# Row maxima of a cross attention in blocks of 128 query rows that cross the units, seven blocks a batch instead of eight

### What does this kernel compute?

```python
def _mha(x, y, ...):                       # x: 56 rows of 128, y: 1500 rows of 64
    xn, yn = _ln(x, lnx_g, lnx_b), _ln(y, lny_g, lny_b)
    q = jnp.einsum('bsc,hcd->bhsd', xn, wq)
    k = jnp.einsum('btc,hcd->bhtd', yn, wk)
    v = jnp.einsum('btc,hcd->bhtd', yn, wv)
    a = jax.nn.softmax(jnp.einsum('bhsd,bhtd->bhst', q, k) * D ** (-0.5), axis=-1)
    o = jnp.einsum('bhst,bhtd->bhsd', a, v)
    ...
```

### Which lines change?

For the first cross attention (FoldedLayer) the 896 query rows of a batch are cut into seven blocks of 128. Unit 0 and unit 2 find the maxima of four blocks, the last of which reaches 64 rows into the next unit; units 1 and 3 find three. The number of maxima in each step follows. Since the fourth block of unit 0 reaches into the third chunk of queries, this chunk's matmuls are put ahead of the third block on TensorE, and its first batch's subtraction ahead of the third block's reduction on VectorE. The second cross attention (StackedLayer) keeps its blocks.

```diff
     def pe_max(self, pe, n):
-        w, i = 1 + n // UNIT_MAX, n % UNIT_MAX
+        w, i = self.max_of(n)
...
-        nc.tensor.matmul(K.ps[0:BR, self.MAX_BANKS[n % len(self.MAX_BANKS)], 0:KC], rows, keys, start=True, stop=True
+        nc.tensor.matmul(K.ps[0:self.layer.BLOCK, self.MAX_BANKS[n % len(self.MAX_BANKS)], 0:KC], rows, keys, start=True, stop=True
                          ).then_inc(self.mx_mm, 1)
...
     def act_max_rows(self, act, w):
-        for b in range(NBLK):
-            nc.scalar.mul(self.layer.max_rows(w)[:, BR * b:BR * b + BR], K.ps[0:NBLK, self.ROW_BANK, 0:BR],
-                          K.minus_block[0:NBLK, b:b + 1]).then_inc(self.row_done, 1)
+        n, rows = len(self.layer.BLOCKS[w]), self.layer.BLOCK
+        for b, at in enumerate(self.layer.BLOCKS[w]):
+            nc.scalar.mul(self.layer.rows_tile()[0:n, at:at + rows], K.ps[0:n, self.ROW_BANK, 0:rows],
+                          K.minus_block[0:n, b:b + 1]).then_inc(self.row_done, 1)
...
 class FoldedLayer:
-    MAX_FIRST, MAX_AT = 3, ((1, 1, 1, 1), (1, 1, 1, 1), (1, 1, 1, 1))
+    BLOCK = 128
+    BLOCKS = [[NB * UC * (w // 2) + 128 * b for b in (range(4, 7) if w % 2 else range(4))] for w in range(UNITS)]
+    FEW, MANY = ((1, 1, 0, 1), (1, 0, 1, 1), (1, 1, 0, 1)), ((1, 1, 1, 1), (1, 1, 1, 1), (1, 1, 1, 1))
+    MAX_FIRST, MAX_AT = 3, (FEW, MANY, FEW, FEW)
...
     def max_ready(self, w, b):
-        return [(self.ql_done, NB * (b // 2) + 1 if w == 0 else NB * HEADS // 4)] + [self.high_ready] * self.unit(w)[0]
+        if w == 0:
+            chunk = (self.BLOCKS[0][b] + self.BLOCK - 1) // (4 * SQ)
+            return [(self.ql_done, NB * chunk + 1)]
+        return [(self.ql_done, NB * HEADS // 4)] + [self.high_ready] * self.unit(w)[0]
...
     def max_operands(self, w, b, k):
         u, _ = self.unit(w)
-        c = UC * w + BR * b
-        return self.K.Q[:, c:c + BR], self.K.YH[:, KEYS * u + KC * k:KEYS * u + KC * k + KC]
+        c = self.BLOCKS[w][b]
+        return self.K.Q[:, c:c + self.BLOCK], self.K.YH[:, KEYS * u + KC * k:KEYS * u + KC * k + KC]
...
             xa0.pe_first_max(pe, 0)
             xa0.pe_first_max(pe, 1)
+            xl0.pe_queries(pe, 2)
             pe.wait_ge(xl0.ql_done, 2 * NB)
             xa0.pe_first_max(pe, 2)
-            xl0.pe_queries(pe, 2)
             xl0.pe_queries(pe, 3)
             xa0.pe_first_max(pe, 3)
...
             xl0.dve_queries(dve, 0)
             xl0.dve_queries(dve, 1)
-            for b in range(NBLK):
-                xa0.dve_first_max(dve, b)
-            xl0.dve_queries(dve, 2)
+            xa0.dve_first_max(dve, 0)
+            xa0.dve_first_max(dve, 1)
+            xl0.dve_queries(dve, 2, range(1))
+            xa0.dve_first_max(dve, 2)
+            xa0.dve_first_max(dve, 3)
+            xl0.dve_queries(dve, 2, range(1, NB))
             xl0.dve_queries(dve, 3)
```

More of the change, by code:

```diff
@@ L33 @@
 NBLK = UC // BR
-UNIT_MAX = NBLK * NKC
 STEP_T = 4
@@ L656, in pe_first_max, with max_count, row_count, max_of @@
             rows, keys = self.layer.max_operands(0, b, k)
-            last = nc.tensor.matmul(K.ps[0:BR, self.FIRST_BANKS[n % 2] + k, 0:KC], rows, keys, start=True, stop=True)
+            last = nc.tensor.matmul(K.ps[0:self.layer.BLOCK, self.FIRST_BANKS[n % 2] + k, 0:KC], rows, keys, start=True, stop=True)
         last.then_inc(self.first_mm, 1)
+    def max_count(self, w):
+        return NKC * sum(len(b) for b in self.layer.BLOCKS[1:w])
+    def row_count(self, w):
+        return sum(len(b) for b in self.layer.BLOCKS[0:w])
+    def max_of(self, n):
+        w = next(w for w in range(1, UNITS) if n < self.max_count(w + 1))
+        return w, n - self.max_count(w)
     def maxima(self, w, k, i):
-        done = self.layer.MAX_FIRST + UNIT_MAX * w + sum(sum(n) for n in self.layer.MAX_AT[:k]) + sum(self.layer.MAX_AT[k][:i])
-        return range(done, min(done + self.layer.MAX_AT[k][i], UNIT_MAX * (UNITS - 1)))
+        at = [n for v in range(UNITS) for step in self.layer.MAX_AT[v] for n in step]
+        slot = STEP_T * (UNIT_STEPS * w + k) + i
+        done = self.layer.MAX_FIRST + sum(at[:slot])
+        return range(done, min(done + at[slot], self.max_count(UNITS)))
     def pe_max(self, pe, n):
         nc, K = self.K.nc, self.K
-        w, i = 1 + n // UNIT_MAX, n % UNIT_MAX
+        w, i = self.max_of(n)
         b, k = divmod(i, NKC)
@@ L684, in pe_max_rows @@
             pe.wait_ge(self.mx_done, w)
-            pe.wait_ge(self.row_done, NBLK * w)
+            pe.wait_ge(self.row_done, self.row_count(w))
             if w >= 2:
                 pe.wait_ge(self.layer.finished, w - 1)
-        nc.tensor.transpose(K.ps[0:NBLK, self.ROW_BANK, 0:BR], K.xa_MX[0:BR, :], K.ident[0:BR, 0:BR]
+        n, rows = len(self.layer.BLOCKS[w]), self.layer.BLOCK
+        nc.tensor.transpose(K.ps[0:n, self.ROW_BANK, 0:rows], K.xa_MX[0:rows, 0:n], K.ident[0:rows, 0:rows]
                             ).then_inc(self.mt_done, 1)
@@ L698, in pe_scores @@
         if t == 0:
-            pe.wait_ge(self.row_done, NBLK * (w + 1))
+            pe.wait_ge(self.row_done, self.row_count(w + 1))
             for r in self.layer.scores_ready(w):
@@ L804, in dve_first_max @@
         bank = self.FIRST_BANKS[n % 2]
-        nc.vector.tensor_reduce(K.xa_MX[0:BR, b:b + 1], K.ps[0:BR, bank:bank + NKC, 0:KC], axis=AX.XY,
+        rows = slice(0, self.layer.BLOCK)
+        nc.vector.tensor_reduce(K.xa_MX[rows, b:b + 1], K.ps[rows, bank:bank + NKC, 0:KC], axis=AX.XY,
                                 op=ALU.max).then_inc(self.first_max, 1)
@@ L814, in dve_max @@
             dve.wait_ge(self.mx_done, w - 1)
-        nc.vector.tensor_reduce(K.xa_MP[0:BR, i:i + 1], K.ps[0:BR, self.MAX_BANKS[n % len(self.MAX_BANKS)], 0:KC], axis=AX.X,
+        nc.vector.tensor_reduce(K.xa_MP[rows, i:i + 1], K.ps[rows, self.MAX_BANKS[n % len(self.MAX_BANKS)], 0:KC], axis=AX.X,
                                 op=ALU.max).then_inc(self.mx_read, 1)
-        if i == UNIT_MAX - 1:
+        if n + 1 == self.max_count(w + 1):
             self.dve_unit_max(dve, w)
[L820 to L825, removed]
     def dve_unit_max(self, dve, w):
         nc, K = self.K.nc, self.K
-        dve.wait_ge(self.mx_read, UNIT_MAX * w)
+        n, rows = len(self.layer.BLOCKS[w]), slice(0, self.layer.BLOCK)
+        dve.wait_ge(self.mx_read, self.max_count(w + 1))
         dve.wait_ge(self.mt_done, w)
-        nc.vector.tensor_reduce(K.xa_MX[0:BR, :], K.xa_MP[0:BR, :].rearrange("p (b k) -> p b k", b=NBLK), axis=AX.X,
+        nc.vector.tensor_reduce(K.xa_MX[rows, 0:n], K.xa_MP[rows, 0:NKC * n].rearrange("p (b k) -> p b k", k=NKC), axis=AX.X,
                                 op=ALU.max).then_inc(self.mx_done, 1)
@@ L968, in act_queries, with dve_queries @@
             nc.scalar.copy(self.by_head(K.Q, every, c, u), self.q_psum(every, c, u)).then_inc(self.qh_done, 1)
-    def dve_queries(self, dve, c):
+    def dve_queries(self, dve, c, batches=range(NB)):
         nc, K, low = self.K.nc, self.K, slice(0, 64)
         dve.wait_ge(self.qh_done, NB * (c + 1))
-        for u in range(NB):
+        for u in batches:
             q = self.by_head(K.Q, low, c, u)
@@ L1005, in max_operands, with rows_tile @@
         u, _ = self.unit(w)
-        c = UC * w + BR * b
-        return self.K.Q[:, c:c + BR], self.K.YH[:, KEYS * u + KC * k:KEYS * u + KC * k + KC]
-    def max_rows(self, w):
-        return self.K.QM[0:NBLK, UC * w:UC * w + UC]
+        c = self.BLOCKS[w][b]
+        return self.K.Q[:, c:c + self.BLOCK], self.K.YH[:, KEYS * u + KC * k:KEYS * u + KC * k + KC]
+    def rows_tile(self):
+        return self.K.QM
     def pe_scores(self, out, w, t):
@@ L1096 @@
     FIRST_BLOCKS = (0, 2, 1, 3)
-    MAX_FIRST, MAX_AT = 3, ((1, 1, 1, 1), (1, 1, 1, 1), (1, 1, 1, 1))
+    BLOCK = BR
+    BLOCKS = [[UC * w + BR * b for b in range(NBLK)] for w in range(UNITS)]
+    MAX_FIRST, MAX_AT = 3, (((1, 1, 1, 1), (1, 1, 1, 1), (1, 1, 1, 1)),) * UNITS
     G_HEADS = 4
@@ L1200, in max_operands, with rows_tile @@
         return self.K.Q[:, c:c + BR], self.K.KS[:, 2 * G + b // 2, KEYS * u + KC * k:KEYS * u + KC * k + KC]
-    def max_rows(self, w):
-        return self.K.Q[0:NBLK, UC * w:UC * w + UC]
+    def rows_tile(self):
+        return self.K.Q
     def pe_scores(self, out, w, t):
```

### What did one profiled run look like?

How to read it: one execution, slowest core, us unless ns; L and a number is a source line. 1 busy time by engine, 2 the same in 40 slices (tenths; PEclk the granted TensorE clock), 3 DMA queues, 4 the chain that set the end, 5 groups by cost and what they waited for, 6 DMA issues and landing times.

```text
span 202.1 us, 4285 instructions; the slowest of 8 cores (201.2 to 202.1 us)
## 1 busy us (share of the span) xinstructions
PE 190.9 (94%) x1707; PEld 146.2 (72%) x1707; DVE 111.7 (55%) x246; ACT 115.3 (57%) x282; POOL 54.5 (27%) x58
## 2 busy tenths in 40 slices
PE   8989999699899999999998899989999998989995
PEld 8966767567565666645478899879677786769994
DVE  5159588897674766701043262359798884123421
ACT  2137886256685476465434665522878768852662
POOL 5705646520089992000001400132000000103000
DMA  6999870000000599986991000299400000000000
GB/s 117 268 252 287 263 253 3 2 0 3 0 0 2 120 216 209 207 167 185 302 292 56 2 3 0 99 298 263 176 3 0 3 0 5 3 0 3 0 0 11
DMA packets 3602, 20.58 MB, mean 102 GB/s; under 512 B 545, under 2 KB 1045, under 8 KB 2431
## 3 DMA queue, kind: packets, MB, share of 16 engines
q1 hardware_dynamic: 3583, 20.32, 37.2%
HBM read 15.65 MB, written 0.06 MB: 78 GB/s over the span
## 4 chain that ended last, share of the span: by engine, by line
PE 81%; DVE 10%; ACT 3%; issue 3%; POOL 2%; DVEq 0%; POOLq 0%
PE ps L1022 10%; PE ps L676 8%; PE ps L117 8%; PE ps L1308 7%; PE ps L1299 7%; PE ps L1015 6%; PE ps L1016 5%; PE ps L1222 5%; PE ps L1208 4%; DVE xa_MP L815 2%; PE ps L657 2%; PE ps L522 2%; PE ps L529 2%; PE ps L242 2%; PE ps L953 2%
## 5 line engine op out<-in xcount | busy, mean ns | idle before, releaser
L782 ACT ACTIVATE arena<-ps 125x448 f32<-125x448 f32 x96 | 48.3, 544 | 21.3 <-PE ps L1016 13.0
L815 DVE TENSOR_REDUCE xa_MP<-ps 112x1 f32<-112x500 f32 x72 | 44.8, 673 | 13.7 <-PE ps L676 13.2
L1335 ACT ACTIVATE arena<-ps,consts 128x112 f32<-128x112 f32 x64 | 17.2, 360 | 11.9 <-PE ps L1308 11.9
L117 PE MATMUL ps<-minus_half 128*128 128x128 f32 x142 | 21.7, 306 | 0.9 <-POOL euler L1564 0.9
L117 PEld LDWEIGHTS ps<-minus_half 128*128 128x128 f32 x142 | 20.4, 220 | 2.2 <-issue 1.1
L185 POOL TENSOR_TENSOR ln_rstd<-ln_var,minus_half 112x1 f32<-112x1 f32 x9 | 5.1, 568 | 60.1 <-DVE ln_var L169 60.1
L1022 PE MATMUL ps<-arena,ytw 125*64 125x448 f32 x96 | 20.6, 551 | 0.0
L1208 PEld LDWEIGHTS ps<-Q,KS 128*125 128x125 f32 x96 | 15.6, 186 | 4.8 <-issue 1.8
L1208 PE MATMUL ps<-Q,KS 128*125 128x224 f32 x96 | 18.3, 285 | 0.7 <-ACT arena L782 0.4
L1015 PE MATMUL ps<-Q,YH 128*125 128x448 f32 x48 | 18.8, 392 | 0.0
L1016 PE MATMUL ps<-QM,YLM 128*125 128x448 f32 x48 | 17.5, 366 | 0.0
(11 more groups left out here) (175 smaller groups left out, 294.8 us busy)
## 6 DMA issues: line engine op xcount, KB each, us to landing
W<-in_w SPq DMA_DIRECT2D x4, 2048.0 KB
KS<-W SPq DMA_DIRECT2D x12, 375.0 KB, 6.7
V<-in_fold SPq DMA_DIRECT2D x1, 1280.0 KB, 17.5
arena<-in_a SPq DMA_DIRECT2D x2, 512.0 KB, 12.2
arena<-in_a SPq DMA_DIRECT2D x1, 1024.0 KB, 6.8
arena<-in_a SPq DMA_DIRECT2D x3, 256.0 KB, 7.5
arena<-in_ctxT SPq DMA_DIRECT2D x1, 750.0 KB, 10.8
arena<-in_ctx SPq DMA_DIRECT2D x1, 672.0 KB
```

The lines of the kernel that those rows point to most:

```text
L117: self.nc.tensor.matmul(self.ps[:, bank, 0:128], some, some, start=True, stop=True, skip_group_check=True)
L782: nc.scalar.activation(K.PT[:, st % 2, i, :], K.ps[0:TT, self.SCORE_BANKS[n % len(self.SCORE_BANKS)], 0:UC], ACT.Exp, scale=self.scale).th ...
L815: nc.vector.tensor_reduce(K.xa_MP[0:BR, i:i + 1], K.ps[0:BR, self.MAX_BANKS[n % len(self.MAX_BANKS)], 0:KC], axis=AX.X, op=ALU.max).then_i ...
L1335: nc.scalar.activation(K.hT[:, e % 2, f, :], ps[:, self.H_BANKS[e % 2], T * f:T * f + T], ACT.Gelu, bias=self.b1[:, NF * e + f:NF * e + f ...
```

### How fast was the old version?

| | |
|---|---|
| median of 3 runs | 204.22 us (204.14 to 204.93) |
| profiled execution | 203.92 us, span 202.1 us on its slowest core |
| spans of the 8 cores | 201.2 to 202.1 us, granted TensorE clock 1.00 on all |
| TensorE (PE) busy | 190.9 us, 94% of the span |
| VectorE (DVE) busy | 111.7 us, 55% |
| ScalarE (ACT) busy | 115.3 us, 57% |
| reductions of the maxima (L815, both cross attentions) | 72, of 673 ns each |

### What did the forecast say?

TensorE, busy 12.00 of 12.00 us, was taken to bound the first cross attention: 1.35 us saved less 0.35 lost at the start gives 1.0, with shorter unit-0 waits 1.1; 204.2 - 1.1 = 203.1 us, range 202.3 to 204.2.

### What happened to the run time?

Run time went down by 0.56%.

The changed kernel takes 202.95 us (median of 10 runs, 202.73 to 203.97) against 204.25 us before in the same comparison. Over all runs of both the ratio is 0.9944, with a 95% interval of 0.9927 to 0.9962: 1.14 us less, between 0.8 and 1.5 (the two medians alone lie 1.30 us apart).

The account below looks back on a forecast made before the run.

Parts of the forecast that it names:

- 1.35 us saved on TensorE: First cross attention, units 1 and 3: six maxima matmuls of 500 keys go, 6 x 0.225 = 1.35 us off TensorE.
- 0.35 us lost at the start: Unit-0 maxima: one more VectorE subtraction between reductions, 0.34 us; row transpose and all scores start about 0.35 us later.
- about 0.1 us gained from shorter waits in unit 0: TensorE's waits for reductions in unit 0 may give a few tenths more; the total goes from 1.0 to 1.1 us.
- A matmul's price: Each maxima matmul of 500 keys holds the chain of waits about 0.225 us; wider stationary block streams the same columns.
- the 1.92 us: Start of unit 0: two background transposes on TensorE, released by the third reduction's end; moved 0.34 us, they end last.
- VectorE's reductions lie beside the path: First cross attention: the six reductions removed lie beside the path; VectorE's reductions matter only where TensorE waits for them.
- few tenths more from shorter waits for reductions in unit 0: Unit 0: TensorE's waits for reductions may give a few tenths of a us beyond the net 1.0 us.
- The way to the other side: Start: fourth block awaits third chunk's ScalarE copy, reductions slip 1.65 us; about 204.5 us. Slower by over 0.5%: 0.08.

### Why the forecast of the sum was right and two of its terms were not

The forecast was 203.1 us, from 1.35 us saved on TensorE, 0.35 us lost at the start and about 0.1 us gained from shorter waits in unit 0; measured were 202.95 us, 1.14 us less than before (0.8 to 1.5), and in the trace the cross attention is 0.95 us shorter. The sum holds by luck: the start was forecast 0.35 us too dear and the gain 0.40 us too large, and nothing ties these two errors to one another.

**The main cause.** The change takes six maxima matmuls off TensorE and the six reductions that belong to them off VectorE, three of each in unit 0 and three in unit 2 (a unit is eight heads of one batch, and most of its maxima are found in the steps of the unit before it), and the time falls just there: 0.45 us in unit 0, 0.53 in unit 2, 0.03 more in unit 1, nothing in the rest. With both put back, the new start and the blocks of 128 rows kept, the kernel took 203.97 us, 0.9996 of before. That the gain comes from these matmuls on TensorE, as forecast, is shown in unit 2, where leaving out the matmuls alone gave 0.53 us and shortening the reductions alone nothing. In unit 0 the runs don't part the two.

**A matmul's price was right.** The chain of waits gave 0.22 to 0.23 us for 500 keys and 128 rows as for 112 rows, and with ScalarE's scaling of the value weights moved behind a copy, in the kernels with and without the change, three matmuls and reductions less shortened the time up to the end of unit 0 by 0.68 us, that is 3 x 0.225. The Trainium skill's page "TensorE: Matmul & The Clock Gate", section "Back-to-back issue gap", gives for a matmul by itself N / 2.4 + 2.5 ns at the full clock, an estimate of 211 ns for 500 columns. The trace (0.22 to 0.23 us at a granted clock of 1.00) agrees with that within a tenth; the 131 ns that the same section gives for a sustained stream of 512 columns isn't seen here.

**The start was mis-sized: 0.35 us forecast, 0.00 in the trace.** The step that failed was that the row transpose, which turns unit 0's maxima into a row, and all scores would start about 0.35 us later, with two background matmuls that make keys (the prediction calls them transposes). These did start 0.28 us later, counted from the first reduction, but the row transpose only 0.08 us later. It now follows their start by 1.78 us, where it had followed by 1.98, so TensorE had had some 0.2 us to spare there; the prediction had taken the 1.92 us that the profile shows for them as the time they hold TensorE. The copies of the maxima on ScalarE ended 0.35 us later. But before the change the first scores had not been waiting for them. They stood behind the first maxima of unit 1 on TensorE, and those behind the last subtraction of queries on VectorE; the copies had been done 0.42 us ahead of the first score. And the subtraction put between the reductions was not added but moved: three instead of four were left behind them, and the last ended 7.78 us after the first reduction instead of 8.13. So the change lengthened one chain into its slack and shortened the chain that had ended last. That the first score stands at 9.05 us where it stood at 9.03 is luck once more: the first maxima of unit 1 now follow the row transpose and eight small matmuls on TensorE, at 8.27 us, and they had started at 8.28.

**The gain was mis-sized too: 1.35 us forecast, 0.95 given.** Two waits on ScalarE gave part of it back. In unit 0, ScalarE scales the value weights (two of 0.71 us) ahead of a copy from a bank of PSUM, the memory that TensorE writes to; VectorE's subtraction from that bank follows the copy, and TensorE's third job of background transposes waits for both. TensorE came there 0.42 us earlier than before, counted from the first reduction, waited 0.74 us instead of 0.52, and so began the job only 0.19 us earlier. With the copy ahead of the scaling the wait was 0.10 us and the kernel took 202.28 us; with the same done to the kernel before, the change was worth 1.24 us in the cross attention. In unit 2 one score stands 0.30 us in the chain instead of 0.20; by the trace scores without a maximum between them (0.41 us each) come faster than ScalarE's exponentials (0.54 us) empty their three banks. That second reason was read from the trace and not tried alone. The wider blocks and the start add up to 0.13 us (stage of 64.41 us with both put back, 64.28 before). In sum: -1.35 + 0.22 + 0.10 + 0.13 = -0.90 us, against 0.95 measured; the 0.05 between them is not placed. Nor is it clear how far the 0.13 belongs in the sum, as without the scaling's wait 1.24 of the 1.35 us arrive, and the late score alone makes up for nearly all of the rest.

**"VectorE's reductions lie beside the path" holds while the matmuls stand, and is open in unit 0 without them.** With the six matmuls put back and the reductions cut to almost nothing the cross attention took 64.33 us, 0.08 less than with both put back: alone, the reductions are beside the path, as forecast. With the six reductions put back in place and the matmuls left out it took 63.88 us, 0.53 less than with both, and all of that in unit 2 (13.14 to 12.61). In unit 0 the time did not move (22.46 and 22.45 us); only both cuts together gave 0.51 us there. In that run TensorE waited 0.45 us for a bank that VectorE had not yet read. VectorE had idled for 1.92 us until ScalarE's copy of the third background job, and behind it a subtraction, three reductions and the unit's last reduction stood in a row that ended 0.12 us ahead of the row transpose. So behind that job TensorE and VectorE end close together, and a cut on TensorE alone brings little in this stretch. It doesn't follow that the matmuls alone would bring nothing in unit 0: in that run all three missing matmuls lie behind the job, and in the changed kernel two of the three lie ahead of it. The forecast's few tenths more from shorter waits for reductions in unit 0 did not come: shortening the reductions gave 0.08 us, and another wait, that for the third background job, became 0.22 us longer.

The Trainium skill's page "Perfetto Trace Analysis", section "Identifying the Most-Contended Engine", says to optimize the engine with the highest occupancy first, and to judge TensorE's headroom by the busy share of its weight loads, or by its share of the peak work, rather than by how busy its matmuls are. From 73.3 to 86.0 us of the kernel before (core 6, unit 2) matmuls were busy for 12.70 of 12.70 us, weight loads for 7.68 and VectorE for 7.92. Going by the weight loads, VectorE would have come ahead of TensorE there; the runs say otherwise, as the cut on TensorE alone gave 0.53 us and the one on VectorE alone nothing.

**The way to the other side**, the reduction chain slipping by a whole reduction of 1.65 us, did not come: ScalarE's copies of the third chunk of queries ended at 40.06 us, ahead of the subtraction that needs them at 41.03 us, and the third and fourth reductions ran without a gap (3.33 us for both).

### What carries over to other kernels?

When work is put into one of several chains that meet at an instruction, ask which of them ends last there and by how much; moving an operation inside one engine's order can lengthen one chain and shorten another. Count a saving on a full engine only up to the next wait: measure the slack of the engine that releases its buffers, since an engine that has just idled can still be late when its next work stands in a row behind one wait. Where both engines' work is cut together, put one back at a time before giving the gain to either, and see to it that the gaps left on the other engine lie where the change has them.

### What was not expected of the hardware?

- A reduction over 500 elements in PSUM took 0.67 us alone whether it had 112 or 128 rows, and a matmul of 500 columns the same 0.22 to 0.23 us; the sixteen more rows cost nothing but a slightly longer weight load (0.19 us against 0.17, behind other matmuls).
- Two of ScalarE's scalings moved by one place in its order were worth 0.64 us of the cross attention in the changed kernel (0.35 in the kernel before), two thirds of what seven blocks instead of eight brought, although ScalarE was busy for only 57% of the span.
